# Two wide projection products in one bank, and a mixer gate in groups of four

## What was changed

The projection of a step becomes two products of 98 columns, both in the first bank of the scores, where it was four of 49 in two banks; the residual add reads them there. In the loops of attention, TensorE's value products move behind the first norm slot, ScalarE's last inverse deviation moves behind the exponential, VectorE's norm placement of slot 1 moves ahead of the shuffle of the denominators, and GpSimd's doublings and offset adds are put in another order; four slots of the norm plan change. In the mixer the drives of a unit are formed by one operation, silu runs in groups of four, and GpSimd's last adds start one unit sooner.

```diff
-        SCORES, PROJ = slice(0, 2 * QH * TOK), slice(2 * QH * TOK, 2 * QH * TOK + TOK)
+        SCORES, PROJ = slice(0, 2 * QH * TOK), slice(2 * QH * TOK, 2 * QH * TOK + PAIR)
...
                     for i in range(2):
-                        for f in range(2):
-                            x = 2 * i + f
-                            last = nc.tensor.matmul(ps_s[C * i:C * i + C, f, PROJ], wt(b, "pT"), oT[s % 2][:, x * TOK:(x + 1) * TOK], start=True, stop=True)
+                        last = nc.tensor.matmul(ps_s[C * i:C * i + C, 0, PROJ], wt(b, "pT"), oT[s % 2][:, i * PAIR:(i + 1) * PAIR], start=True, stop=True)
...
                     if live(s):
                         scores(s)
-                    if live(s - 1):
-                        values(s - 1)
                     if live(s - 2):
                         attend(s - 2)
                     norms(s, 0)
+                    if live(s - 1):
+                        values(s - 1)
...
                     behind(s - 1, 2)
-                    roots(s - 1, 2)
                     if live(s - 1):
                         exponential(s - 1)
                     behind(s, 0)
+                    roots(s - 1, 2)
...
-                    own = ps_s[:, :, PROJ].rearrange("p f (y x) -> p f y x", x=WS)
+                    own = ps_s[:, 0, PROJ].rearrange("p (f y x) -> p f y x", f=2, x=WS)
...
+                    place_norms(s - 1, 1)
                     if live(s - 2):
                         spread_denominators(s - 2)
-                    place_norms(s - 1, 1)
...
                     doubles(s - 2, 0)
-                    doubles(s - 2, 1)
                     if live(s + 1):
                         spread_queries_keys(s + 1)
-                    offsets(s - 3, 1)
-                    offsets(s - 1, 0)
+                    doubles(s - 2, 1)
+                    doubles(s - 2, 2)
+                    offsets(s - 1, 1)
                     if live(s):
                         shift(s)
-                    doubles(s - 2, 2)
+                    offsets(s - 1, 0)
...
-    INSIDE = {(1, 0): ((0, 1), (1, 0), (2, 0)), (1, 1): ((3, 0), (4, 0), (5, 0)), (2, 0): ((5, 1), (6, 0), None), (2, 1): ((7, 0), (7, 1), None)}
+    INSIDE = {(1, 0): ((0, 2), (1, 0), (2, 1)), (1, 1): ((3, 1), (4, 0), (5, 0)), (2, 0): ((5, 1), (6, 0), None), (2, 1): ((7, 0), (7, 2), None)}
...
-        GROUP = 6
+        GROUP = 4
...
-        drive = [[sb(f"drive{i}_{c}", [P, CH]) for c in range(2)] for i in range(2)]
+        drive = [sb(f"drive{i}", [P, 2, CH]) for i in range(2)]
...
-                    for c in range(2):
-                        stt(drive[k % 2][c][:], ps_b[k % 2][:, 0:n], tw("bB"), powers.lead[:, c, :], ALU.add, ALU.mult).then_inc(forced, 1)
+                    stt(drive[k % 2][:], ps_b[k % 2][:, 0:n].unsqueeze(1).to_broadcast([P, 2, n]), tw("bB"), powers.lead[:], ALU.add, ALU.mult).then_inc(forced, 2)
...
-                    dve.wait_ge(forced, 2 * k + c + 1)
-                    nc.vector.tensor_tensor_scan(turned[p][c][:], ones[:], drive[p][c][:], state[:, c, f:f + 1], ALU.mult, ALU.add).then_inc(summed, 1)
+                    dve.wait_ge(forced, 2 * k + 2)
+                    nc.vector.tensor_tensor_scan(turned[p][c][:], ones[:], drive[p][:, c, :], state[:, c, f:f + 1], ALU.mult, ALU.add).then_inc(summed, 1)
...
-                    if k > 10:
-                        leave(order[2 * (k - 11)])
-                        leave(order[2 * (k - 11) + 1])
-                for j in order[2 * (UNITS - 11):grouped]:
+                    if k > 9:
+                        leave(order[2 * (k - 10)])
+                        leave(order[2 * (k - 10) + 1])
+                for j in order[2 * (UNITS - 10):grouped]:
```

## What the kernel has to compute

```python
# window attention, 64 windows of 49 tokens in each image, 8 heads
attn = softmax(q @ k.T * SCALE + bias)
o = (attn @ v).transpose(0, 2, 1, 3).reshape(B_, N, C)
o = o @ p['proj_w'].T + p['proj_b']
x = shortcut + window_reverse(o)

# mixer
y = _solve_im(u, a, W_B, b_B, dt)      # linear recurrence, run as running sums
x = y @ W_C.T + b_C + (u @ W_D.T + b_D)
x = gelu(x)
out = x * sigmoid(x) + u
```

## Where the time went without the edit

| | before |
|---|---|
| median of 3 runs | 918.51 us |
| profiled execution | 921.08 us, span 919.2 us |
| mean granted TensorE clock | 0.944 |
| TensorE matmul busy | 820.9 us, 89% of the span |
| ScalarE busy | 673.9 us, 73% |
| VectorE busy | 627.8 us, 68% |
| GpSimd busy | 505.5 us, 55% |

### Its profile

One profiled execution on the slowest core, in us unless ns is written; L12 is line 12 of the kernel. 1 busy time (PEld: TensorE's weight loads), 2 busy tenths in 40 slices (PEclk: granted clock), 3 DMA queues, 4 the chain that ended last, 5 costly groups with the idle time before them and its releaser, 6 DMA issues. The chain is left out here.

```text
span 919.2 us, 27928 instructions
## 1 busy us (share of the span) xinstructions
PE 820.9 (89%) x11050; PEld 496.7 (54%) x11050; DVE 627.8 (68%) x1406; ACT 673.9 (73%) x1324; POOL 505.5 (55%) x577
## 2 busy tenths in 40 slices
PE   6789999999999799899999999987998779747996
PEld 2257777777777433577777777764333344323342
DVE  3648888888888312388888888885124997778448
ACT  4567888888887665578888888877665757654677
POOL 5068877887787000588788778872741858100000
PEclk9989999999999799599999999998898989777999
DMA  3000000000000000000000000000100000000003
GB/s 105 1 2 2 3 3 2 4 3 3 3 2 2 1 1 1 2 2 4 3 3 3 4 2 3 4 2 2 56 0 1 0 1 0 0 0 1 1 21 121
DMA packets 4072, 8.67 MB, mean 9 GB/s; under 512 B 834, under 2 KB 3112, under 8 KB 3944
## 3 DMA queue, kind: packets, MB, share of 16 engines
q1 hardware_dynamic: 3944, 6.90, 2.3%
HBM read 3.68 MB, written 3.21 MB: 7 GB/s over the span
## 5 line engine op out<-in xcount | busy, mean ns | idle before, releaser
L755 POOL TENSOR_TENSOR at_prob<-at_prob,at_mx 98x784 f32<-98x784 f32 x128 | 192.2, 1502 | 98.1 <-DVE at_mx L667 96.8
L662 DVE TENSOR_TENSOR at_prob<-at_ps_s,table 98x784 f32<-98x784 f32 x128 | 124.1, 969 | 38.2 <-PE at_ps_s L457 38.1
L457 PE MATMUL at_ps_s<-k_bd,q_bd 64*98 64x196 f32 x1024 | 119.8, 353 | 8.5 <-DVE X L702 4.2
L667 DVE TENSOR_REDUCE at_mx<-at_prob 98x16 f32<-98x784 f32 x128 | 122.5, 957 | 0.1
L577 ACT ACTIVATE at_prob<-at_prob 98x784 f32<-98x784 f32 x128 | 109.0, 852 | 18.1 <-POOL at_prob L755 17.9
L488 PE MATMUL at_ps_t<-common,at_prob 98*98 98x98 f32 x1024 | 114.0, 255 | 6.0 <-ACT at_prob L577 6.0
L582 ACT ACTIVATE at_probT<-at_ps_t 98x784 f32<-98x784 f32 x128 | 104.2, 814 | 7.4 <-PE at_ps_t L488 6.0
L733 POOL TENSOR_TENSOR k_bd<-at_k_sb,common 128x392 f32<-128x392 f32 x128 | 109.0, 852 | 0.0
L488 PEld LDWEIGHTS at_ps_t<-common,at_prob 98*98 98x98 f32 x1024 | 88.1, 128 | 15.7 <-ACT at_prob L577 8.5
L457 PEld LDWEIGHTS at_ps_s<-k_bd,q_bd 64*98 64x98 f32 x1024 | 77.6, 165 | 34.2 <-issue 18.3
L739 POOL TENSOR_SCALAR X<-X,folded_pb 128x392 f32<-128x392 f32 (+2 forms) x34 | 40.9, 1206 | 90.5 <-PE at_ps_t L523 90.5
(11 more groups left out here) (212 smaller groups left out, 1499.4 us busy)
## 6 DMA issues: line engine op xcount, KB each, us to landing
out<-res SPq DMA_DIRECT2D x14, 224.0 KB, 2.0
block_w<-in_blocks SPq DMA_DIRECT2D x2, 485.5 KB, 4.6
pat<-in_patches SPq DMA_DIRECT2D x12, 56.0 KB, 2.9
ew<-in_ew SPq DMA_DIRECT2D x1, 512.0 KB, 4.1
tail_w<-in_tail_w SPq DMA_DIRECT2D x1, 475.5 KB, 3.2
table<-in_biases SPq DMA_DIRECT2D x2, 150.1 KB
ew<-in_ew SPq DMA_DIRECT2D x1, 256.0 KB, 4.3
common<-in_common SPq DMA_DIRECT2D x1, 204.0 KB, 2.8
```

Source lines behind the costliest of these rows:

```text
L457: last = nc.tensor.matmul(ps_s[0:PAIR, h, f * QH * TOK:(f + 1) * QH * TOK], q_bd[s % 2][r, f, :, :].rearrange("p i q -> p (i q)"), k_bd[s ...
L662: nc.vector.tensor_tensor(prob[s % 2][:], ps_s[0:PAIR, :, SCORES].rearrange("p h (f x) -> p h f x", f=2), own, ALU.add).then_inc(biased, 1)
L667: nc.vector.reduce_max(mx[s % 2][:], prob[s % 2][:].rearrange("p h f (j k) -> p (h f j) k", k=TOK), AX.X).then_inc(max_ready, 1)
L755: nc.gpsimd.tensor_tensor(scored, scored, mx[s % 2][:].unsqueeze(2).to_broadcast([PAIR, 2 * NH, TOK]), ALU.subtract).then_inc(shifted, 1)
```

## Measured

Faster: a run takes 1.3% less time than it did.

The changed kernel takes 906.37 us (median of 4 runs, 905.31 to 907.97); the kernel before, on the same chip, 918.63 us (now a median of 4, 916.67 to 920.97). The ratio is 0.9866, with a 95% interval of 0.9841 to 0.9891: 12.3 us faster. The two profiled executions lie further apart than the medians, 905.31 us against 921.08 us.

A forecast was written before the change was run, and what follows sets the result against it. TensorE was taken to bound attention and VectorE's queue the mixer; about 5 us from the projection, nothing net from the reordering, and 1 us twice from the mixer made 7 us: 911.5 us, range 902 to 920.

The forecast's parts named there:

- 5 us for the projection: Attention's projection: at most 0.07 us x 128 steps = 9 us saved on TensorE, 60% of it taken, about 5 us.
- TensorE sets the pace, nearly every instruction taken off shortens the step, as long as the chain to the exponential and the transposes keeps up: Attention: TensorE busy 301.49 of 320.00 us, so nearly every instruction taken off it shortens the step; no size of its own.
- one other chain: Attention: scores, bias add, maxima, GpSimd subtraction, exponential, transposes must keep up with TensorE; no size given.
- The size of the projection's saving: Attention's projection on TensorE: four 98-column matmuls hold it near 0.30 us per step instead of 0.37 us.
- The 0.43 us for four matmuls that never overlap: Attention's projection: upper time for four 98-column matmuls at 0.11 us each; the overlapped time near 0.30 us was taken instead.
- The gains and losses of the reordering cancel: Attention's new orders: earlier denominators and exponential against attend's stalls of 0.1 to 0.2 us in some steps; net nothing.
- the right gain, the shuffle that waited for attend: Attention: attend ahead of values lets the shuffle between bias add and maxima, held to attend's end, start sooner; no size.
- the right loss: Attention: attend has only the scores, 0.84 us, to hide the probabilities' copy; some steps stall TensorE 0.1 to 0.2 us.
- the strongest rival: Attention: attend stalls on the copy in most steps, 19 us less 9 us, giving about 928 us; slower had chance 0.17.
- The exponential ahead of the last root: Attention, ScalarE: exponential no longer delayed to 211.06 us by the root, with 0.32 us of TensorE idle; counted within the cancelling reordering.
- The mixer's 2 us: Mixer: one drive operation saves perhaps 0.06 us x 14 = 1 us; groups of four and earlier residual adds about 1 us.
- Both gains that were forecast: Mixer: VectorE's joint drive operation saves its fixed part, about 1 us; fewer residual adds trail the last scan, about 1 us.

## Review

### Why the forecast was right in its direction, and which steps of it failed

The forecast was 911.5 us in a range of 902 to 920 us, faster with a chance of 0.60. The kernel took 906.4 us. Direction and range held; the gain is 12.3 us where 7 were forecast, and it comes from another place than the sum had it: of its terms, 5 us for the projection and 2 us for the mixer measured nothing when each was tried alone, and the reordering, put at nothing, brought 7.5 us. That the sum came near was luck in good part.

**The main cause.** The changed order of TensorE's list, with attend (the weighted sums) directly behind the scores, shortens a ring that set the pace of the steps. Before, it ran scores, values and attend on TensorE, then shuffle of the denominators, maxima and residual add on VectorE, then the scores of the next step, which wait for the residual add since the projection shares a bank with them: 3.62 us in a step without norms. With attend ahead of the values the shuffle starts 1.85 us after the scores instead of 2.08 us, held by the bias add alone, and the step is 3.39 us. With that move undone in the changed kernel, the time is 918.8 us (ratio to before 1.0009, 0.9990 to 1.0029): all 12 us are gone. With the ring's last link cut in the kernel that has only the wide projection (the projection put in another bank) the ratio is 0.9931 against 1.0001, 912.5 us against 919.3 us. The same move also ends a second wait, that of the transposes for the exponential in the first steps of rows of windows (a row is eight steps): 6.0 us in sum before, 2.7 us with the projection and this move alone, 0.0 us in the changed kernel; those steps fell from 4.12 to 3.87 us. In the traces the two effects are of one size, 2.8 us in twelve plain steps and 3.0 us in twelve first steps.

**The second half.** The move and the wide projection alone gave 0.9931 (913.2 us), about 6 us. The changed kernel with only its norm plan put back gave 0.9931 as well (910.4 us on a chip where the kernel before took 916.9 us), against 0.9866 for the whole change. So the other half is the new norm plan's, which puts norm work where TensorE would wait for the copy of the probabilities. Whether the plan would pay with the early attend alone, without the other engines' new orders, was not run.

**"TensorE sets the pace, nearly every instruction taken off shortens the step, as long as the chain to the exponential and the transposes keeps up": failed.** It was read from TensorE's matmuls being busy 301 of 320 us. It named one other chain and not the ring, and neither kept up. With the wide projection alone the kernel took 919.3 us (ratio 1.0001, 0.9984 to 1.0018), although each projection was 0.06 us shorter, 7.7 us in 128 steps. The plain step stayed at 3.62 us; TensorE waited 0.06 us longer for the residual add (0.40 us for 0.34). The first step of a row stayed at its 4.1 us; there the transposes waited 0.38 us for the exponential in place of 0.32 us. Where a step has one norm piece, TensorE's own list (3.61 us) and the ring (3.62 us) were equal, so shortening only one brings nothing. That was visible in the trace of before: from start to start the ring's links, 0.84 + 0.61 + 0.63 + 0.27 + 0.88 + 0.39 us, fill the 3.62 us of the step, with 0.34 us of TensorE idle for the residual add. The Trainium skill, "Perfetto Trace Analysis", section "Identifying the Most-Contended Engine", says that the matmul busy share is no good measure of how near TensorE is to its limit, because the matmuls are pipelined; this case agrees that it misleads, though for its waits: 94% busy, and 7.7 us of saved work that shortened nothing.

**The size of the projection's saving: nearly right.** Forecast from 0.37 to 0.30 us per step, measured from 0.37 or 0.38 to 0.32 us. (The 0.43 us for four matmuls that never overlap should read 4 x 0.11 = 0.44 us; nothing hangs on it.) It pays only once the ring is loosened: with the projection and the move of the values together the ratio is 0.9931, and the middle 48 steps of both attentions take 374.5 us in the changed kernel against 379.0 us with the new orders and the old projection.

**"The gains and losses of the reordering cancel": failed, and this is the term that was mis-sized.** The orders and the norm plan without the wide projection and the mixer brought 7.5 us (912.4 us, ratio 0.9918, 0.9889 to 0.9946). The forecast named the right gain, the shuffle that waited for attend, but gave it no price, since it did not follow the shuffle to the residual add and on to the scores. It named the right loss too: attend now waits for the copy of the probabilities. That costs 0.21 us in one step of the trace, yet TensorE's idle time ahead of attend is only 6.7 us in sum after, 3.2 us before, far from the 19 us of the strongest rival. The new norm plan keeps it low: with the plan of before it was 9.5 us and the ratio 0.9931.

**The exponential ahead of the last root, counted among the gains: no effect shown.** With it put back in the changed kernel the ratio was 0.9895 (0.9859 to 0.9931, overlapping the changed kernel's 0.9841 to 0.9891), with attention steps of nearly the same sum (481.1 us for 481.9). The 0.32 us wait of the transposes, which the forecast laid to the root, goes with attend's and the values' new places.

**The mixer's 2 us: failed.** Alone it brought nothing that can be measured (918.7 us, ratio 0.9994, 0.9980 to 1.0007). Both gains that were forecast came: the drives got 17.7 - 16.0 = 1.7 us shorter in VectorE's list, and the work behind the last scan fell from 11.2 to 8.9 us. The step that failed is that nothing else would change: the scans grew by 42.0 - 39.4 = 2.6 us, and the stretch from the first to the last went from 66.9 to 68.8 us. The 3.4 us that the mixer seems to gain between the traces of before and after go with the granted clock: 3.3 us of them lie ahead of the first scan, in 12.4 us at 0.72 of full speed before and 9.1 us at 1.00 after.

**A part that stays open: how much the clock gave.** The first 8 steps of both attentions fell by 5.0 us, more than the middle 48 (2.7 us) or the last 7 (2.5 us). In the first attention it is 30.6 to 29.6 us, with a granted clock of 0.89 over these steps before and 1.00 after; the kernel with the wide projection alone had 1.00 as well and took 29.5 us, so this 1 us goes with the clock. In the second it is 32.2 us at 0.82 to 28.2 us at 0.94; five other kernels took 29.5 to 29.8 us there at 0.86 to 0.93, whatever their order, so some 2.5 us of the 4.0 go with the clock too. Whether the schedule brings the better clock, or the moment of the execution, one trace of each kernel can't tell. On one chip the kernel before had three executions of 913.9 to 914.1 us at a mean clock of 0.956, and there the changed kernel with only the exponential put back took 905.6 us at 0.957: some 8 us of difference remain where the clock is the same.

### What to carry to other kernels

Before pricing a saved instruction, follow one step from an engine's first operation back to itself through every wait, also the waits that only guard a shared bank; if that ring is as long as the busiest engine's list, a shorter list buys nothing. Where two branches enter the ring, only the later one counts, and moving it in its list can be enough. A wait of 0.1 to 0.4 us that recurs in each step matters more than a large sum of waits elsewhere. When two limits are nearly equal, judge the parts of a change together: here the projection gave 0, the orders 7.5 us, all together 12.3 us. And compare the granted clock of each stage before a difference between two traces is called a gain.

### What was not expected of the hardware

TensorE's clock after the MLP, ahead of the second attention. Busy time and clock in stretches, of before and of after (columns as above, PEclk third from the end):

```profile
366.00:370.00 4.00, 1.18 (x32) 1.09 (x32) 0.97 (x4) 1.70 (x3) 0.39 (x1) 0.89 0.01 2
...
382.00:386.00 4.00, 4.00 (x24) 2.77 (x24) 2.84 (x4) 2.30 (x4) 3.99 (x5) 0.50 0.00 0
386.00:390.00 4.00, 4.00 (x76) 2.68 (x72) 1.78 (x4) 1.25 (x2) 1.09 (x2) 0.55 0.02 4
390.00:394.00 4.00, 3.65 (x90) 2.83 (x80) 2.58 (x7) 3.14 (x6) 3.25 (x4) 1.00 0.00 0
```

```profile
366.00:370.00 4.00, 2.60 (x40) 1.14 (x48) 0.96 (x2) 3.43 (x8) 2.26 (x3) 0.50 0.00 0
370.00:374.00 4.00, 2.61 (x62) 1.50 (x48) 0.17 (x1) 2.13 (x4) 1.85 (x4) 0.75 0.01 4
...
378.00:382.00 4.00, 3.83 (x62) 3.16 (x59) 3.36 (x8) 3.55 (x5) 3.99 (x6) 0.90 0.01 4
382.00:386.00 4.00, 3.93 (x91) 2.81 (x88) 3.05 (x8) 3.55 (x7) 3.15 (x5) 1.00 0.00 0
```

In before TensorE is busy 1.18 us of 4 from 366 us, its clock falls to 0.50 of full speed, the lower of its two levels (1.2 and 2.4 GHz), and it is back at 1.00 only from 390 us, although TensorE is busy all of 382 to 390 us at the slow level. In the changed kernel the clock is back by 382 us. All kernels with the wide projection and an earlier attend or another bank had it back by about 382 us as well; the changed kernel with the values first again and the orders alone had it back by about 386 us, the projection alone by about 390 us. So the stage that follows an idle stretch ran slower than the same work in the middle, and traces of two schedules differ there by some us for that reason too. The Trainium skill, "TensorE: Matmul & The Clock Gate", section "What's actually happening", says that the default state is throttled and activity releases the throttle; the rows agree in direction.

Shorter VectorE operations did not shorten the mixer: the same scan, unchanged in shape, took 1428 ns on average before and 1524 ns with the mixer's change alone. In the five kernels with the old mixer it took 1382 to 1428 ns, in the five with the new one 1523 to 1526 ns, so the change does it. Whether it is the joint buffer of the two drives, the other groups of silu or GpSimd's earlier adds was not tried.
